# Four graph networks on one core: the fourth sums rows first and projects then, and ranks of the second half leave out four row blocks

### Which function is being tuned?

```python
def _dilate_pattern(adj_bool, mask_b):
    def step(carry, n):
        row = jnp.take(carry, n, axis=0)
        nbi = row.astype(jnp.int32)
        num = jnp.sum(nbi)
        sf = jnp.where(num > T_DIL, (num + K_DIL - 1) // K_DIL, 1)
        rank = jnp.cumsum(nbi)
        rm = row & (rank % sf == 0)
        rm = jnp.where((mask_b[n] != 0) & (num > 1), rm, False)
        carry = carry.at[n].set(row & ~rm)
        carry = carry.at[:, n].set(carry[:, n] & ~rm)
        return (carry, None)
    ...

def _L2_gnn_ref(x, adj, weight, bias):
    adj_self = adj + jnp.eye(N)
    d = adj_self.sum(axis=2) ** (-0.5)
    adj_norm = adj_self * d[:, :, None] * d[:, None, :]
    support = jnp.einsum('bni,io->bno', x, weight)
    return jnp.einsum('bnm,bmo->bno', adj_norm, support) + bias

h = jnp.maximum(_layernorm(x), 0.0); x = x + _L0_gnn_ref(h, adj, ...)
h = jnp.maximum(_layernorm(x), 0.0); x = x + _L1_gnn_ref(h, adj, nodemask, ...)   # _dilate and three layers
h = jnp.maximum(_layernorm(x), 0.0); x = x + _L2_gnn_ref(h, adj, weight, bias)
h = jnp.maximum(_layernorm(x), 0.0); x = x + _L3_gnn_ref(h, adj, U)
```

### What does the change do?

In the removal phase the entries in rows of the first half (`nb < LOW`, 4 blocks) are also counted for the upper four column blocks; the counts are kept and added to the bias `kb` as `kbhigh`. In `fuse_phase` the ranks of pieces that begin at column 512 then start from row block 4 and take `kbhigh` as bias. In `gcn_phase` the normalised rows, already times the degree factor, are the weights, and 512 columns of the adjacency (with the identity added to its diagonal blocks by VectorE) are streamed; the sums come out transposed, are copied to SBUF and projected by `W2` then.

```diff
@@ removal_phase, far_counts (PE), and the end of the vector engine's part
+                        if nb < LOW:
+                            for jb in range(LOW, NB):
+                                add(pl[:, NB + jb - LOW, b:b + 1], T8[:, b, nb, jb * P:(jb + 1) * P], K["ones8"][:, 0:1])
...
+                    if nb == LOW + 1:
+                        v.tensor_copy(lowcount[:], pl[:, NB:NB + LOW, :])
...
+                v.tensor_tensor(K["kbhigh"][:], high, lowcount[:], ALU.add)
@@ fuse_phase, ranks (PE) and distances (ACT)
-                        for jb in range(last_jb + 1):
+                        first_jb, last_jb = lo // P, min(nb, (hi - 1) // P)
+                        for jb in range(first_jb, last_jb + 1):
...
+                        bias = K["kb"][:, tile:tile + 1] if lo == 0 else K["kbhigh"][:, nb - NB // 2, b:b + 1]
@@ gcn_phase, PE
-                def sums(b, ibs):
-                    for ib in ibs:
-                        for jb in range(NB):
-                            mm = t.matmul(acc[ib // HB][:, ib % HB, :], adjT[b % 2][:, jb, ib * P:(ib + 1) * P],
-                                          sup[b % 2][:, jb, :], start=(jb == 0), stop=(jb == NB - 1))
+                def sums(b, hf):
+                    sl = slice(hf * HALF, (hf + 1) * HALF)
+                    for jb in range(NB):
+                        if hf == 0 and jb % HB == 0:
+                            pe.wait_ge(h_ready, 2 * b + jb // HB + 1)
+                        mm = t.matmul(agg[b % 2][:, sl], hs[b % 2][:, jb, :], adjT[b % 2][:, jb, sl], start=(jb == 0), stop=(jb == NB - 1))
+                    mm.then_inc(agg_ready, 1)
...
                 for b in range(B):
+                    pe.wait_ge(loop_added, b + 1)
+                    sums(b, 0)
                     if b > 0:
+                        project(b - 1, 1)
+                    if b + 2 < B:
+                        jump(b + 2)
+                    sums(b, 1)
                     pe.drain().then_inc(adj_used, 1)
+                    project(b, 0)
+                project(B - 1, 1)
@@ gcn_phase, ACT
+                normalise(0)
                 for b in range(B):
+                    if b + 2 < B:
+                        entry(b + 2)
+                    if b + 1 < B:
+                        normalise(b + 1)
+                    turned_sums(b, 0)
+                    turned_sums(b, 1)
                 norm_root(nc, act, K, w, 2 * B)
-                norm_apply(nc, act, lambda t: K["X"][:, t, :], h[:], w, 2 * B, h_ready)
+                norm_apply(nc, act, lambda t: K["X"][:, t, :], K["h"][:], w, 2 * B, h_ready)
@@ gcn_phase, DVE
+                def self_loops(b):
+                    adjacency_there(dve, b)
+                    for jb in range(NB):
+                        own = adjT[b % 2][:, jb, jb * P:(jb + 1) * P]
+                        last = v.tensor_tensor(own, own, K["ident"][:], ALU.add)
+                    last.then_inc(loop_added, 1)
...
+                degrees()
                 normalise(0)
+                self_loops(0)
                 for b in range(B):
                     if b + 1 < B:
                         normalise(b + 1)
+                    if b > 0:
+                        finish(b - 1, 1)
+                    if b + 1 == B:
                         norm_mean(nc, dve, tiles(K["X"], 0, NB), w)
                         norm_scale(nc, dve, w, 2 * B)
+                    if b + 1 < B:
+                        self_loops(b + 1)
                     finish(b, 0)
                     if b + 1 == B:
                         next_parts()
-                    finish(b, 1)
-                    if b + 1 < B:
-                        support(b + 1)
+                finish(B - 1, 1)
```

More of the change, by code:

```diff
@@ L493, in removal_phase @@
     SPLIT = 4
+    LOW = NB // 2
     by_vector = [4, 3, 2, 1] + [0] * (NB - 4)
@@ L513, in removal_phase @@
         y16 = s.sb("y16", [P, B], F16)
+        lowcount = s.sb("lowcount", [P, LOW, B], F32)
         beyond = [s.sb(f"beyond{i}", [P, B], F32) for i in range(2)]
@@ L926, in _ @@
                     dve.drain().then_inc(far_params, 1)
+                high = K["kb"][:].rearrange("p (b t) -> p t b", t=NB)[:, LOW:NB, :]
+                v.tensor_tensor(K["kbhigh"][:], high, lowcount[:], ALU.add)
                 staying(NB - 1, range(B))
@@ L1039, in ranks @@
                             pe.wait_ge(dist_ready, n - NR + 1)
-                        last_jb = min(nb, (hi - 1) // P)
-                        for jb in range(last_jb + 1):
+                        first_jb, last_jb = lo // P, min(nb, (hi - 1) // P)
+                        for jb in range(first_jb, last_jb + 1):
                             a = max(jb * P, lo)
                             mm = t.matmul(prank[n % NR][:, a - lo:hi - lo], T8[:, b, jb, nb * P:(nb + 1) * P],
-                                          K["fore8"][:, a - jb * P:hi - jb * P], start=(jb == 0), stop=(jb == last_jb))
+                                          K["fore8"][:, a - jb * P:hi - jb * P], start=(jb == first_jb), stop=(jb == last_jb))
                         mm.then_inc(rank_ready, 1)
@@ L1151, in distances @@
                         tile = b * NB + nb
-                        a.activation(dist[n % NR][:, 0:hi - lo], prank[n % NR][:, 0:hi - lo], ACT.Abs, bias=K["kb"][:, tile:tile + 1])
+                        bias = K["kb"][:, tile:tile + 1] if lo == 0 else K["kbhigh"][:, nb - NB // 2, b:b + 1]
+                        a.activation(dist[n % NR][:, 0:hi - lo], prank[n % NR][:, 0:hi - lo], ACT.Abs, bias=bias)
                         act.drain().then_inc(dist_ready, 1)
@@ L1626, in gcn_phase @@
         c = dict(col=s.sb("col", [P, 8], F32), var_ready=s.sem("var_ready"), dev_ready=s.sem("dev_ready"))
-        h = K["h"]
-        hT = K["spare"][:, 0:N]
         eT = K["spare"][:, N:2 * N]
+        hs = [s.sb(f"hs{i}", [P, NB, D], F32) for i in range(2)]
+        aggT = s.sb("aggT", [P, N], F32)
         y = s.sb("y", [P, HB, D], F32)
-        sup = [s.sb(f"sup{i}", [P, NB, D], F32) for i in range(2)]
         dinv = s.sb("dinv", [P, z.T], F32)
@@ L1634, in gcn_phase @@
         w = norm_buffers(s.sb, s.sem, "n", NB)
-        tp = s.ps("tp", [P, N])
+        agg = [s.ps(f"agg{i}", [P, N]) for i in range(2)]
         pr = [s.ps(f"pr{i}", [P, NB, D]) for i in range(2)]
-        acc = [s.ps(f"acc{i}", [P, HB, D]) for i in range(2)]
-        adj_used, cols_ready, eT_ready, hT_ready, h_ready, tp_ready, pr_ready, sup_ready, sums_ready, sums_read = (s.sem(n) for n in (
-            "adj_used", "cols_ready", "eT_ready", "hT_ready", "h_ready", "tp_ready", "pr_ready", "sup_ready", "sums_ready", "sums_read"))
+        adj_used, cols_ready, eT_ready, h_ready, loop_added, jump_ready, agg_ready, aggT_ready, pr_ready, pr_read, jump_read = (s.sem(n) for n in (
+            "adj_used", "cols_ready", "eT_ready", "h_ready", "loop_added", "jump_ready", "agg_ready", "aggT_ready", "pr_ready", "pr_read", "jump_read"))
         deg_ready, dinv_ready, bias_added = s.sem("deg_ready"), s.sem("dinv_ready"), s.sem("bias_added")
@@ L1643, in of_half, with adjacency_there @@
             return slice(half * HB, (half + 1) * HB)
-        def projected(b, k, half):
-            return 4 * b + 2 * k + half + 1
+        def adjacency_there(engine, b):
+            if b < 2:
+                engine.wait_ge(first_loaded[b], 32)
+            else:
+                engine.wait_ge(loaded[b % 2], 32 * (b // 2))
         with nc.Block() as block:
@@ L1660, in _, with jump @@
                 t = nc.tensor
[L1662 to L1669, removed]
+                def jump(b):
                     for half in range(2):
-                        pe.wait_ge(hT_ready if k else eT_ready, 2 * b + half + 1)
+                        pe.wait_ge(eT_ready, 2 * b + half + 1)
+                        if b > 0:
+                            pe.wait_ge(jump_read, 2 * (b - 1) + half + 1)
@@ L1673, in project @@
                         for ib in range(half * HB, (half + 1) * HB):
[L1674 to L1678, removed]
-                def sums(b, ibs):
-                    for ib in ibs:
-                        for jb in range(NB):
-                            mm = t.matmul(acc[ib // HB][:, ib % HB, :], adjT[b % 2][:, jb, ib * P:(ib + 1) * P],
-                                          sup[b % 2][:, jb, :], start=(jb == 0), stop=(jb == NB - 1))
-                    return mm
@@ L1687, in _ @@
[L1687 to L1692, removed]
-                for b in range(B):
-                    if b + 1 < B:
[L1695 to L1700, removed]
-                    if b > 0:
[L1702 to L1710, removed]
+                            mm = t.matmul(pr[0][:, ib, :], eT[:, ib * P:(ib + 1) * P], K["Wl"][:, 2, :], start=True, stop=True)
@@ new lines, in jump @@
+                        mm.then_inc(jump_ready, 1)
+                def sums(b, hf):
[5 more added lines that the diff above has]
+                    mm.then_inc(agg_ready, 1)
```

(70 more changed lines are left out.)

### What does the profiler show before the change?

One profiled execution on the slowest core, in us unless ns is written; L12 is line 12 of the kernel. 1 busy time (PEld: TensorE's weight loads), 2 busy tenths in 40 slices (PEclk: granted clock), 3 DMA queues, 4 the chain that ended last, 5 costly groups with the idle time before them and its releaser, 6 DMA issues. The chain is left out here.

```text
span 1309.4 us, 28755 instructions
## 1 busy us (share of the span) xinstructions
PE 1174.6 (90%) x10649; PEld 1013.2 (77%) x10665; DVE 801.0 (61%) x2849; ACT 588.6 (45%) x1533; POOL 114.8 (9%) x129
## 2 busy tenths in 40 slices
PE   4999687986699889998989999899998899998998
PEld 4999665654487777787879999699998599996554
DVE  5998577767456666556535354444545466666983
ACT  4878365666635544545222433413334432232441
POOL 3442000000000000000000000031323010110000
PEclk9999898887799999999999999999999899999999
DMA  8967011110354655644317575145665336452921
GB/s 320 326 258 284 8 25 31 29 24 13 134 192 186 232 226 226 241 178 190 133 49 274 213 304 193 49 157 216 272 245 223 129 130 251 182 211 104 407 85 49
DMA packets 105521, 229.05 MB, mean 175 GB/s; under 512 B 34528, under 2 KB 53152, under 8 KB 105376
## 3 DMA queue, kind: packets, MB, share of 16 engines
q1 hardware_dynamic: 104656, 227.07, 47.1%
q10 hardware_dynamic: 720, 0.07, 0.0%
HBM read 185.70 MB, written 37.75 MB: 171 GB/s over the span
## 5 line engine op out<-in xcount | busy, mean ns | idle before, releaser
L1421 PE MATMUL lay_acc<-lay_z,k_otheradj 128*128 128x128 f32 x1024 | 118.4, 277 | 0.0
L1421 PEld LDWEIGHTS lay_acc<-lay_z,k_otheradj 128*128 128x128 f32 x1024 | 117.2, 194 | 0.0
L1421 PE MATMUL lay_acc<-lay_z,k_keepadj 128*128 128x128 f32 x1024 | 117.0, 275 | 0.0
L1421 PEld LDWEIGHTS lay_acc<-lay_z,k_keepadj 128*128 128x128 f32 x1024 | 115.6, 192 | 0.0
L1469 ACT ACTIVATE lay_junk<-lay_o 128x128 bf16<-128x128 f32 x128 | 37.7, 295 | 125.0 <-DVEq L1558 124.8
L1152 ACT ACTIVATE fuse_dist<-fuse_prank,k_kb 128x512 f16<-128x512 f32 (+2 forms) x96 | 55.3, 576 | 76.4 <-PE fuse_prank L1043 73.1
L1535 DVE TENSOR_TENSOR lay_o<-lay_ring,k_vec 128x512 f32<-128x512 f32 x32 | 22.1, 692 | 105.1 <-PE lay_ring L1414 105.1
L1515 POOL TENSOR_TENSOR lay_bl<-k_vec,k_mask 128x256 f32<-128x256 f32 x32 | 21.2, 662 | 615.4 <-DVEq L1548 611.6
L1043 PE MATMUL fuse_prank<-k_fore,k_T 128*128 128x128 fp8e5 (+3 forms) x416 | 63.8, 293 | 10.8 <-PEq L140 7.6
L333 PE MATMUL att_acc<-att_rhs,att_adjT 128*128 128x130 f32 x512 | 59.9, 280 | 14.1 <-POOLq L285 12.3
L333 PEld LDWEIGHTS att_acc<-att_rhs,att_adjT 128*128 128x128 f32 x512 | 59.2, 196 | 14.6 <-POOLq L285 12.4
(11 more groups left out here) (293 smaller groups left out, 2662.9 us busy)
## 6 DMA issues: line engine op xcount, KB each, us to landing
k_keepadj<-in_adj_cols SPq DMA_DIRECT2D x28, 1024.0 KB, 9.3
k_keepadj<-keptT SPq DMA_DIRECT2D x12, 2048.0 KB, 11.1
k_otheradj<-keptT SPq DMA_DIRECT2D x12, 2048.0 KB, 11.0
att_adjT<-in_adj_cols SPq DMA_DIRECT2D x16, 1024.0 KB, 8.4
k_otheradj<-in_adj_cols SPq DMA_DIRECT2D x16, 1024.0 KB, 10.0
keptT<-k_keepadj SPq DMA_DIRECT2D x16, 1024.0 KB, 4.5
keptT<-k_otheradj SPq DMA_DIRECT2D x16, 1024.0 KB, 4.1
lay_rowf<-in_adj_rows SPq DMA_DIRECT2D x32, 512.0 KB, 14.6
```

Of the source, the lines that this page charges most:

```text
L1421: mm = t.matmul(acc[i % 2][k][:, ib % HB, :], adjT[i % 2][:, jb, ib * P:(ib + 1) * P], zz[i % 2][:, jb, :], start=(jb == 0), stop=(jb == N ...
```

### What were the times without the change?

| what | value |
|---|---|
| time, median of 3 runs (lowest to highest) | 1316.06 us (1312.14 to 1316.32) |
| profiled execution: its own time, its span | 1311.1 us, 1309.4 us |
| busy over the span: TensorE (PE), VectorE (DVE), ScalarE (ACT) | 1174.6, 801.0, 588.6 us |
| `fuse_phase`, 405 to 435 us: PE, DVE, ACT busy, granted clock | 27.76, 16.60, 15.03 us of 30.00, 1.00 |
| removal phase, 200 to 340 us: PE, DVE, ACT busy | 106.07, 102.59, 92.88 us of 140.00 |
| `gcn_phase`, 1047 to 1185 us: PE, DVE, ACT busy, granted clock | 134.91, 90.82, 42.53 us of 138.00, 1.00 |
| adjacency loads of `gcn_phase` (L1656), issue to landing: shortest, median, longest | 8.0, 10.9, 14.1 us |
| last graph's sums in `gcn_phase`; first product of `maxdeg_phase` | 1183.24 to 1197.80 us; 1201.32 us |

### What was predicted before the run?

The prediction took the fourth network (`gcn_phase`) to be bound by TensorE. It summed 1316 - 8 (network) - 13 (ranks) + 2 (counts) = 1297 us, range 1287 to 1308.

### What happened to the run time?

Faster: a run takes 1.5% less time than it did.

The kernel with the change takes 1295.37 us (1293.96 to 1297.04), against 1316.19 us before (1312.14 to 1317.25, the runs of before on the same chips joined): ratio 0.9848, 95% interval 0.9824 to 0.9872. The profiled execution of after took 1293.96 us, its span is 1292.2 us.

What follows compares the result with a forecast made beforehand.

Steps and rivals of the forecast that it cites:

- The network's period: In `gcn_phase`, time from one graph's first sums to the next falls from 19.3 to 17.7 us; 7 periods save about 12 us.
- The network's start: In `gcn_phase`, the first sums no longer wait for the turned copy and first projection, and come about 4.5 us earlier.
- The end that gives back: At the end of `gcn_phase`, the next network's first normalisation and three-way split no longer hide behind the last sums: about 8.5 us exposed.
- The ranks: In `fuse_phase`, leaving out four row blocks in four pieces removes 16 products per graph, counted as 1.7 us, 13 us in all.
- The counts: In the removal phase, 128 added one-column counts take about 4 us, half of it hidden, so 2 us slower.
- The way to slower: In `gcn_phase`, self loops queue on the DVE, each graph's sums start 5 us late, costing 35 us: about 1332 us; slower 0.05.

### Why was the prediction right?

The main cause of the measured outcome, 1316.19 to 1295.37 us: TensorE sets the pace in both stretches that changed, and the change takes work from it there. It was busy 132.97 of 136.06 us in the seven periods of `gcn_phase` before (from one graph's first sums to the next graph's) and 120.27 of 121.93 us after; in the stretch with the ranks (`fuse_phase`, from the first layer's first sums to its last) its busy time fell by 14.9 us. With `gcn_phase` changed alone the kernel took 1302.77 us, with the ranks changed alone 1305.23 us; in the traces the first gave 11.0 us and the second 10.8 us, 21.8 us together, and the medians differ by 20.8 us.

The forecast of 1297 us was 1.6 us too high. It took 8 us for `gcn_phase` (12 for its periods and 4.5 for its start, less 8.5 at its end) and 13 us for the ranks, less 2 us for the counts. That it came so close is in part luck: `gcn_phase` gave 3.0 us more, the ranks 2.2 us less, and the counts' 2 us did not come. Term by term:

- **The network's period.** Forecast: from 19.3 to 17.7 us, in all seven periods alike, about 12 us (seven times 1.6 is 11.2). Measured: the five in the middle fell from 19.40 to 17.81 us, as forecast, 8.0 us together. The first fell by 2.4 and the last by 3.75 us, which the forecast did not see: 14.1 us in all. In the last period of the kernel before, TensorE waited 2.18 us for VectorE's scaled rows, and that wait went. The wide columns are the smaller part: with 128 columns streamed in the new order a middle period took 18.37 us, so the width is worth 0.56 us and the new order 1.03 us, 0.87 of it the transposes.
- **The network's start.** Forecast 4.5 us earlier; measured 5.3 us (19.1 to 13.8 us from its first product to its first sums).
- **The end that gives back.** The forecast was that the next network's normalisation and split, hidden behind the last sums before, would stand exposed, 8.5 us; measured 8.4 us (18.1 to 26.5 us from the last graph's sums to the next network's first product). With the normalisation and split put ahead of the last copies and finishes, 6.0 us of it came back and the kernel took 1289.85 us: those two, queued behind the last sums, are most of that loss.
- **The ranks.** Forecast 13 us, measured 10.8 us. The products left out were sized right: 2.2 us a graph, and TensorE's busy time fell by 14.9 us, in seven graphs about 2.1 us each. But the first graph's ranks, which stand ahead of all sums, took 17.9 us with the change and 17.6 to 17.9 us without, and of the rest 4.1 us came back as TensorE's waits, among them those for ScalarE's distances and copies. The forecast had counted 1.7 us a graph for all eight; it was 1.5 us for seven.
- **The counts.** 128 products of one column more in the removal phase, forecast to make it 2 us slower; this is the term that was wrong. With the same granted clock of 0.77 the removal phase took 182.9 us with them and 183.0 us without. TensorE was busy 2.2 us longer there and idle 2.3 us less: the counts went into time in which it waited for others. One thing stays open. Without the counts 6 of 13 executions beside the experiments had a mean granted clock of 0.959 or above and took 5 to 6 us less than the others of their kernel; of 18 executions with the counts none had that clock, and one stood out as much (1294.35 us at 0.955, against 1299.0 to 1300.7 us at 0.949). Whether the counts make the higher clock rarer, no run here settles; that they cost nothing is shown at the same clock.
- **The way to slower.** It was that the self loops, the additions of the identity to an adjacency, come late behind a late load, and each graph's sums start 5 us late. In the trace of after no sums but the first graph's wait for them (1.21 us). For the last graph they began at 1154.10, when its load had landed, and took 1.75 us; its sums began at 1157.27, right behind the projection of the graph before, with 1.4 us to spare.

The two gains of `gcn_phase` less its end, and the ranks: 14.1 + 5.3 - 8.4 = 11.0, and 11.0 + 10.8 = 21.8 us, against 8 + 13 - 2 = 19 us forecast.

### What carries over to other kernels?

Turning a sum round so that a transpose falls away can be worth more than the wider columns that it also brings (here 1.03 against 0.56 us a period): price the two apart, and look at the first and the last period by themselves, as they may wait where the others do not. When a reordering moves the last product of a stage closer to the stage's end, look at what the next stage used to prepare behind it; here 8.4 us went that way, and an earlier place in the queues of ScalarE and VectorE brought 6.0 of them back. And compare two traces by stretches: a stretch whose code did not change tells how much of the difference belongs to the execution and not to the change.

### What did the runs show of the hardware?

Stretches in which TensorE works in short bursts differ by some us between executions of the same code, with the granted clock. Twelve keep-busy products ahead of the second layer (products that only keep TensorE at work) took 4.20 us in the kernel before and 5.28 us in the kernel with `gcn_phase` changed alone, whose code is the same there. The timelines of both, before first:

```profile
663.20 4.20 PE L1302 MATMUL lay_acc<-k_fore,k_ident 128*128 128x512 fp8e5 x12 [2.23 <-PEq L140]
667.23 1.95 PE L1414 MATMUL lay_ring<-k_Wr,k_h 128*128 128x128 f32 x16
```

```profile
665.43 5.28 PE L1302 MATMUL lay_acc<-k_fore,k_ident 128*128 128x512 fp8e5 x12 [2.23 <-PEq L140]
670.51 2.39 PE L1414 MATMUL lay_ring<-k_Wr,k_h 128*128 128x128 f32 x16
```

Both follow an idle time of 2.23 us; the clock came back to 2.4 GHz later in the second (granted clock 0.85 against 0.92 in the stretch up to the layer's first sums), and still cost the first projection 0.44 us (2.39 against 1.95). The removal phase likewise took 180.3 us at a granted clock of 0.81 and 182.7 to 183.6 us at 0.77 in five other executions, with the counts and without. Whole executions of one kernel divide the same way: of nine of the kernel before, four took 1311.6 to 1312.3 us at a mean granted clock of 0.959 to 0.962, and five 1316.2 to 1317.9 us at 0.953 to 0.955. The Trainium skill, "TensorE: Matmul & The Clock Gate", section "What's actually happening", says that the number of products at the low clock varies between runs of one kernel; the rows agree, in that the same twelve products took 4.20 us in one execution and 5.28 us in another.
